# Four transformer layers on eight cores: the orthogonal factor made without its signs, plain fp32 in layer 0, and a new opening

## Chip, cores and metric

The kernel runs on the 8 cores of one Trainium2 chip. Each core takes 4 of the 32 sequences and works alone. The metric is the device time of the slowest core in microseconds, the median of several executions.

## What is computed

`x` is (32, 128, 144) and `cond` (32, 144). Four layers follow each other. Layers 0, 2 and 3 are attention with 16 heads of 9 and an MLP of 576 (in layer 3 four experts, two of them chosen by a gate). Layer 1 is a rotation that depends on the condition:

```python
# layer 0: adaLN from silu(cond), qkv, LayerNorm of q and k, softmax, proj, gelu MLP
x = x + g_msa * attention(...);  x = x + g_mlp * mlp(...)
# layer 1
U, _ = jnp.linalg.qr(P)                    # P is 144 x 64, the same for all sequences
R = expm(A(silu(cond) @ W.T + b))          # one skew 64 x 64 matrix a sequence
z = x @ U
x = x + (z @ R - z) @ U.T
# layers 2 and 3: like layer 0 without the norm of q and k; layer 3 with 4 experts
```

## The kernel before

**An order written by a planner.** Every piece of work is a *stage* with a position in `order()`. `plan()` plays the five engines through with assumed durations and writes down, for each engine, a fixed list of stages and the PSUM bank of each. Each engine then runs its list in order and waits on semaphores, so an instruction that waits holds up everything behind it on its engine. DMAs are issued by SyncE (SP). Where the planner expects a gap on TensorE (PE) it puts `hum` matmuls: 128x128 bf16 on the bits of the `eye` tile, with no use but to keep the engine active (line 1807).

**Layer 0, 2, 3.** A core has B = 4 sequences, taken in pairs `u` for attention and in groups `m` of two for the MLP. For each pair: statistics on VectorE (DVE) (`ln`), power -1/2 on GpSimd (POOL), normalised rows (`xh`), a transpose on PE (`xt`), scale and shift from the condition on ScalarE (ACT) and DVE into `FA` (`xe`), and `xs`. The matrix products are made of reduced-precision fp32 (fp32r): `xs` splits an operand into a rounded part (ACT copies, L1099 and L1101) and a remainder (DVE subtractions, L1436 and L1438; for the MLP L1188, L1190, L1542, L1544), and `mm_split` (L1793) adds four matmuls. Weights are split the same way: `wd` brings a piece of at most 577 columns to the staging tiles `SG`, `SGS`, `wt` rounds it on ACT (L1083, L1084), `wl` makes the remainder on DVE (L1403, L1404). In layer 0 `wc` first centres the q and k columns for each head. `WF[2]` is the same tile as `WF[0]`, so layer 2's MLP weights are not split before layer 0's last `up`.

**Layer 1, the factor chain.** U is made in 9 steps (t = 0 to 8) of panels of W = 8 columns. Partitions 0 to 63 carry the elimination of P, partitions 64 to 127 that of the factor whose pivots give the signs, one panel behind. In a step: `fo` (outer products on DVE, L1652 and L1659), `fw` (POOL copies the panel, L1029), `fd` (PE: L1986 and L1989 the column products, L1992 and L1994 the sums of `OP`), a copy to `EL` (DVE, L1666), then `fk`, 8 columns each of `PH` = pivot plus its comparison (L1684, from t = 1 on), reciprocal (L1687), product (L1693) and subtraction (L1697). Then `US` (L1705), transposes and updates (`fz`, `ft`, `fu`, DVE L1713 and L1719), and beside these the inverse roots on POOL (`fi`, L1036, L1040) and `fn` (PE L2036, ACT L1261) for the next step's lower half.

**Behind the chain.** `pq` makes Q^T Q, DVE makes `PW` = Q^T Q - 3I (L1730). After the last pivot (L1681) `fs` copies the pivots to 64 partitions by a matmul (L2042), DVE takes their signs into `SN` (L1724) and multiplies `PW` by them (L1726). `pu` (PE L2057 to L2059) makes `UT`, `U1`, `U2` from `PW`. Then for each group r of two sequences: `rxt` transposes x, `ru` = U^T x (L1958, L1959), `rz` to the single tile `ZT`, `rr` with `HS` = R - I (L1968), `rw`, `rv` with `UT` (L1975), `re` adds to x (DVE L1642). `HS` is ready since L1778 at the end of the squarings (`ef`).

**The opening.** SP issues qr, luc, condT, condR, eye, mod0, x, half, gqk in this order. PE waits for condT, condR and eye (`d_first`) before anything but `fd`, and POOL waits for half and gqk (`d_small`) before its first stage.

## Time and profile before

| | us |
|---|---|
| median of 3 runs (339.08 to 339.75) | 339.64 |
| profiled execution, its own time | 339.85 |
| span of its slowest core (core 6) | 338.0 |
| spans of all 8 cores | 328.7 to 338.0 |
| PE busy / DVE / ACT / POOL | 314.6 / 206.3 / 155.8 / 77.4 |
| `hum` matmuls on PE, busy | 105.9 of the 314.6 |

Times in the profile are from the start of the span. A row gives start and duration. "x" is a number of instructions. What stands in brackets is the idle time of the engine before the row and what ended it. A plain fp32 matmul shows as two records on PE.

### The profile page before, as it was taken

What the parts mean: (1) busy time and instruction counts of PE and PEld (TensorE: products, weight loads), DVE (VectorE), ACT (ScalarE), POOL (GpSimd) and SP (SyncE); (2) the same over time, 40 slices, a digit from 0 to 9 for tenths busy, and PEclk for the clock granted to TensorE, in tenths of its full rate; (3) what the DMA queues carried; (4) which work ended last, traced back from release to release, by engine and by line L of the source; (5) the groups of instructions that cost most, each with busy time, mean ns of one, the idle gap of its engine ahead of it and who ended that gap; (6) DMA issues with size and microseconds to landing.
All of it is one profiled execution on the core that took longest, in us unless ns stands there. A gap on an engine that the chain in (4) does not pass through costs nothing.

```text
span 338.0 us, 9056 instructions; the slowest of 8 cores (328.7 to 338.0 us)
## 1 busy us (share of the span) xinstructions
PE 314.6 (93%) x3674; PEld 271.6 (80%) x3674; DVE 206.3 (61%) x761; ACT 155.8 (46%) x360; POOL 77.4 (23%) x103
## 2 busy tenths in 40 slices
PE   2999999998999987999999899999999999899994
PEld 2695977987787976888878787889988878799994
DVE  2556853679859898858557877723565385433621
ACT  3225442536316045261454685580716635933830
POOL 3223139217207242123002100204111020020000
PEclk9999987699769999799999989999996997999999
DMA  4757431100002000000146520000000000000000
GB/s 104 209 171 188 154 90 38 43 2 2 0 2 65 3 3 3 0 3 2 51 122 185 143 59 2 0 2 3 3 2 2 0 2 2 1 2 2 17 2 17
DMA packets 9993, 14.37 MB, mean 43 GB/s; under 512 B 2418, under 2 KB 6349, under 8 KB 9824
## 3 DMA queue, kind: packets, MB, share of 16 engines
q1 hardware_dynamic: 9952, 13.80, 14.9%
q8 instruction: 29, 0.48, 0.6%
q14 instruction: 12, 0.10, 0.1%
HBM read 13.49 MB, written 0.31 MB: 41 GB/s over the span
## 4 chain that ended last, share of the span: by engine, by line
PE 62%; DVE 18%; issue 11%; ACT 5%; POOL 2%; DMA 1%; SPq 1%; POOLq 0%; DVEq 0%; ACTq 0%
PE p_S L1807 18%; PE p_B L1793 7%; PE p_B L1943 5%; DVE s_MX L1480 4%; PE p_B L1799 3%; PE p_B L1898 3%; PE p_B L2068 3%; DVE s_PH L1684 2%; PE p_B L1807 2%; DVE s_TM L1693 2%; DVE s_RC L1687 2%; DVE s_EL L1697 2%; PE p_B L1815 1%; PE p_B L1816 1%; PE p_B L1873 1%
## 5 line engine op out<-in xcount | busy, mean ns | idle before, releaser
L1807 PE MATMUL p_S<-s_eye 128*128 128x128 bf16 x1218 | 87.4, 235 | 7.8 <-DMA s_eye<-in_eye 6.5
L1807 PEld LDWEIGHTS p_S<-s_eye 128*128 128x128 bf16 x1218 | 80.6, 107 | 13.1 <-DMA s_eye<-in_eye 6.5
L1480 DVE TENSOR_REDUCE s_MX<-p_S 128x4 f32<-128x512 f32 x48 | 31.0, 684 | 1.9 <-PE p_S L1861 1.6
L1208 ACT ACTIVATE s_H<-p_B,s_pC 128x256 f32<-128x256 f32 (+1 forms) x49 | 22.4, 478 | 16.1 <-PE p_B L1793 15.7
L1943 PE MATMUL p_B<-s_pC,s_H 128*128 128x144 f32 (+1 forms) x220 | 29.1, 288 | 0.0
L1158 ACT ACTIVATE s_Pm<-p_S 128x1024 f32<-128x1024 f32 x24 | 24.1, 1024 | 9.2 <-PE p_S L1889 9.2
L1943 PEld LDWEIGHTS p_B<-s_pC,s_H 128*128 128x128 f32 (+1 forms) x220 | 27.5, 190 | 0.6 <-issue 0.3
L1036 POOL TENSOR_TENSOR s_IS<-s_RC,s_halfp 64x6 f32<-64x6 f32 (+1 forms) x16 | 16.4, 1023 | 49.5 <-DVE s_RC L1687 49.5
L1005 POOL TENSOR_TENSOR s_X<-s_X,s_GA 128x144 f32<-128x144 f32 x12 | 5.9, 488 | 88.5 <-DVE s_GA L1509 88.5
L1001 POOL TENSOR_TENSOR s_s<-s_s,s_half 128x32 f32<-128x32 f32 x4 | 21.7, 5429 | 9.0 <-DVE s_s L1448 9.0
L1799 PE MATMUL p_B<-s_eye,s_QK 128*128 128x128 f32 x144 | 22.1, 289 | 0.7 <-DVE s_QK L1490 0.5
L1684 DVE TENSOR_SCALAR s_PH<-s_EL,s_TH 128x1 f32<-128x1 f32 (+1 forms) x63 | 17.0, 270 | 3.7 <-POOL s_EL L1029 2.4
L1807 PE MATMUL p_B<-s_eye 128*128 128x128 bf16 x267 | 18.5, 231 | 0.7 <-ACT s_FA L1060 0.5
L1015 POOL TENSOR_TENSOR s_X<-s_X,s_GM 128x288 f32<-128x288 f32 x6 | 4.8, 795 | 62.0 <-DVE s_GM L1613 31.9
L1799 PEld LDWEIGHTS p_B<-s_eye,s_QK 128*128 128x128 f32 x144 | 16.3, 145 | 2.7 <-DVE s_QK L1490 0.9
L1807 PEld LDWEIGHTS p_B<-s_eye 128*128 128x128 bf16 x267 | 16.9, 104 | 1.6 <-DVE s_FA L1428 0.6
L1693 DVE SCALAR_TENSOR_TENSOR s_TM<-s_EL,s_RC 128x80 f32<-128x80 f32 (+13 forms) x63 | 16.4, 261 | 2.2
L1793 PE MATMUL p_B<-s_XMh,s_WFh 128*128 128x256 f32 x49 | 15.5, 317 | 0.0
L1622 DVE SCALAR_TENSOR_TENSOR s_CQ<-p_B,s_rw,s_CQ 128x144 f32<-128x144 f32 x14 | 4.5, 363 | 17.2 <-PE p_B L1943 17.2
L1861 PE MATMUL p_S<-s_KT,s_QT 27*128 27x128 f32 x192 | 13.9, 282 | 0.4 <-DVE s_MX L1480 0.4
L1697 DVE TENSOR_TENSOR s_EL<-s_EL,s_TM 128x80 f32<-128x80 f32 (+13 forms) x63 | 12.6, 200 | 2.2
L1793 PE MATMUL p_B<-s_XMs,s_WFs 80*128 80x256 f32 x49 | 13.9, 283 | 0.0
(293 smaller groups left out, 654.8 us busy)
## 6 DMA issues: line engine op xcount, KB each, us to landing
s_pC<-in_rotw SPq DMA_DIRECT2D x8, 256.0 KB, 3.7
s_SG<-in_main SPq DMA_DIRECT2D x6, 288.5 KB, 3.4
s_GATE<-gates SPq DMA_DIRECT2D x3, 576.0 KB, 3.8
s_pC<-in_pack SPq DMA_DIRECT2D x1, 1450.0 KB, 9.0
s_SGS<-in_mains SPq DMA_DIRECT2D x6, 180.3 KB, 4.2
s_pC<-in_mod SPq DMA_DIRECT2D x2, 432.0 KB
s_pC<-in_pack SPq DMA_DIRECT2D x2, 362.5 KB, 5.8
s_pC<-in_rott SPq DMA_DIRECT2D x8, 64.0 KB, 4.4
```

Source lines behind the costliest of these rows:

```text
L1001: e.tensor_tensor(s32[n % 2][:, 3, :], s32[n % 2][:, 2, :], half[:, :], ALU.pow).then_inc(SEM["n1p"], 1)
L1036: e.tensor_tensor(IS[:, c], RC[0:64, c], halfp[0:64, :].to_broadcast([64, n]), ALU.pow).then_inc(SEM["fi"], 1)
L1158: e.activation(Pm[n % 2][:, 1024 * half:1024 * half + 1024], bank["s2", i][:, :], ACT.Exp, scale=SCALE).then_inc(SEM["ex"], 1)
L1208: e.activation(hb[0:n, to, :], bank["up", i][0:n, 0:128 * G], ACT.Gelu_apprx_tanh, bias=b1[l][0:n, 5 * x + to:5 * x + to + 1]).then_inc(SE ...
L1480: e.tensor_reduce(MX[n % 2][:, 4 * q:4 * q + 4], bank["s1", (n, q // 2)][:, 512 * (q % 2):512 * (q % 2) + 512].rearrange("p (h k) -> p h k ...
L1684: link(e.tensor_scalar(PH[q, c:c + 1], x, TH[q, :], x, ALU.is_ge, ALU.add))
L1693: link(e.scalar_tensor_tensor(tm, E[q, k:k + 1, k + 1:W + 1].to_broadcast(size), RC[q, c:c + 1], E[q, k + 1:W + 3, k:k + 1].to_broadcast(s ...
L1697: e.tensor_tensor(x, x, tm, ALU.subtract).then_inc(SEM["fk"], 1)
L1793: r = e.matmul(o, x if swap else y, y if swap else x, start=(j == 0), stop=(j == 3))
L1799: r = e.transpose(bk[:, 128 * j:128 * j + 128], QK[n % NQK][:, c:c + 128].bitcast(F32), eye[:, :])
L1807: e.matmul(bk[:, 0:128], warm, warm, start=True, stop=True)
L1943: ins = e.matmul(bk[:, 256 * i2:256 * i2 + C], hb[0:n, c, 128 * t:128 * t + 128], w2[l][0:n, 5 * x + c, :], start=(c == 0), stop=(c == 4))
```

## The change

**The signs.** `PW` is now (Q^T Q)/2 - 3I/2 and waits for no pivot, so `pu` comes right behind `pq`. The signs are made from the last row of `PH` on one partition (`fs`, DVE), PE multiplies them by themselves (`fh`, an outer product of a 1x128 by a 1x64 row), and DVE multiplies `HS` by it. `ru` and `rz` no longer wait for signs. `ZT` has two tiles, one for each r. Only `rr` waits (`pqh`).

**Layer 0 in plain fp32.** No split of its weights and of its activations: weights land by DMA in their tiles, `mm_plain` makes two fp32 matmuls (128 and 17 rows) in place of four fp32r ones, `xs` and `mxs` are gone in layer 0. `WF[2]` has tiles of its own. `FA` and `FM` exist twice.

**The opening.** condT, condR and x are issued by ACT. POOL waits for half and gqk only at its first power. Gaps of PE that begin in the planner's first 8 us get no `hum`.

**Pivot and panel.** `PH` is made by `scalar_tensor_tensor` in place of `tensor_scalar`. In `fd` the column products stand ahead of the wait for `fo`.

```diff
-for l_, part_, width_ in ((0, "q", 432), (0, "f", FCOLS[0]), (2, "q", 432), (2, "f", FCOLS[2]), (3, "q", 432),
+for l_, part_, width_ in ((2, "q", 432), (2, "f", FCOLS[2]), (3, "q", 432), (3, "f", FCOLS[3])):
...
+                hums = 0 if gap[0] < QUIET else int((now - gap[0] - (HUM[1] if heads["pe"]["fh"] else HUMP)) / HUM[0] / slow)
...
-        WF[2], WQ[2] = WF[0], split_tiles("WQ", 2, 432)
+        WF[2], WQ[2] = split_tiles("WF", 2, FCOLS[2]), split_tiles("WQ", 2, 432)
...
         def scalar_program(e):
+            e.dma_start(condT1[:], a["condT"][0:128]).then_inc(SEM["d_first"], 16)
+            e.dma_start(condT2[:], a["condR"]).then_inc(SEM["d_first"], 16)
+            e.dma_start(X[:], a["x"].rearrange("b t c -> t b c")).then_inc(SEM["d_x0"], 16)
...
                 elif stage == "rz":
                     w.wait_ge(*at("ru", r))
-                    w.wait_ge(*at("ef", 0))
                     if r:
-                        w.wait_ge(*at("rr", r - 1))
-                    e.copy(ZT, bank["ru", i][:, 0:128 * G]).then_inc(SEM["rz"], 1)
+                        w.wait_ge(*at("e1", 7))
+                    e.copy(ZT[r], bank["ru", i][:, 0:128 * G]).then_inc(SEM["rz"], 1)
...
-                        link(e.tensor_scalar(PH[q, c:c + 1], x, TH[q, :], x, ALU.is_ge, ALU.add))
+                        link(e.scalar_tensor_tensor(PH[q, c:c + 1], x, TH[q, :], x, ALU.is_ge, ALU.add))
...
                 elif stage == "fs":
+                    w.wait_ge(*at("fr", NP, W - 1))
+                    e.tensor_scalar(SN[64:65, :].rearrange("p (a b) -> p a b", a=2), PH[64:65, W:W + D].unsqueeze(1).to_broadcast([1, 2, D]),
+                                    0.0, 0.5, ALU.is_ge, ALU.subtract).then_inc(SEM["fsn"], 1)
+                elif stage == "fh":
                     w.wait_ge("pq", 2)
+                    w.wait_ge(*at("ef", 0))
+                    w.wait_ge(*at("pqw"))
+                    e.scalar_tensor_tensor(HS[:, :, :], bank["fh", i][:, 0:D].unsqueeze(1).to_broadcast([128, NPAIR, D]), 4.0, HS[:, :, :],
+                                           ALU.mult, ALU.mult).then_inc(SEM["pqh"], 1)
...
+            def mm_plain(o, X_, W_, m, n, swap):
+                low = 32 if swap else 0
+                for j in range(2):
+                    x, y = X_[j][low:low + 17, m] if j else X_[j][:, m], W_[j][:, n]
+                    r = e.matmul(o, x if swap else y, y if swap else x, start=(j == 0), stop=(j == 1))
+                return r
...
                 elif stage == "fd":
-                    w.wait_ge("d_lu", 16)
-                    w.wait_ge(*at("fo", t))
+                    if t:
+                        w.wait_ge(*at("fe", t - 1))
+                    else:
+                        w.wait_ge("d_qr", 16)
                     if t < NP:
                         for h in range(3):
                             ins = e.matmul(v[0:64, :, W], AQ[:, h, :], AQ[:, h, W * t:W * t + W], start=(h == 0), stop=(h == 2))
...
+                    w.wait_ge("d_lu", 16)
+                    w.wait_ge(*at("fo", t))
...
                 elif stage == "pu":
-                    w.wait_ge("pqw", 3)
+                    w.wait_ge("pqw", 1)
```

## Rows read from the trace of the kernel before

**Rows 1.** The page's first line.

```profile
span 338.0 us, 9056 instructions; the slowest of 8 cores (328.7 to 338.0 us)
```

**Rows 2.** Timeline of DVE: opening, first panel, last pivot.

```profile
3.26 0.34 DVE L1652 TENSOR_TENSOR s_GATE<-s_GATE 64x192 f32<-64x192 f32 x1
...
11.59 0.23 DVE L1666 COPY s_EL<-p_B 64x72 f32<-64x72 f32 x1 [7.99 <-PE p_B L1992]
...
14.21 0.15 DVE L1687 RECIPROCAL s_RC<-s_EL 64x1 f32<-64x1 f32 x1
...
24.91 0.16 DVE L1705 TENSOR_TENSOR s_US<-s_EL,s_RC 64x8 f32<-64x8 f32 x1
...
163.71 0.28 DVE L1681 TENSOR_SCALAR s_PH<-s_EL,s_TH 64x1 f32<-64x1 f32 x1
```

**Rows 3.** Timeline of PE and POOL in the opening.

```profile
6.48 4.23 PE L1807 MATMUL p_S<-s_eye 128*128 128x128 bf16 x44 [6.48 <-DMA s_eye<-in_eye]
...
11.48 2.63 PE L1807 MATMUL p_S<-s_eye 128*128 128x128 bf16 x44
...
12.37 0.20 POOL L1029 COPY s_EL<-s_GATE 64x24 f32<-64x24 f32 x1 [8.91 <-DMA s_gqk<-in_gqk]
```

**Rows 4.** Busy time by stretch: PE, PEld, DVE, ACT, POOL, granted clock, DMA.

```profile
90.00:100.00 10.00, 10.00 (x93) 8.31 (x93) 6.02 (x26) 1.23 (x3) 0.49 (x1) 0.57 0.01 2
...
0.00:164.00 164.00, 151.26 (x1859) 125.59 (x1859) 115.80 (x498) 63.52 (x178) 54.56 (x66) 0.92 0.21 56
```

**Rows 5.** The same for `hum` alone: PE, PEld, granted clock, DMA.

```profile
0.00:164.00 164.00, 65.82 (x898) 61.06 (x898) 0.92 0.21 56
```

**Rows 6.** Groups by form on DVE, whole span: count, busy, mean ns.

```profile
L1684 DVE TENSOR_SCALAR s_PH<-s_EL,s_TH 128x1 f32<-128x1 f32 x56 | 15.1, 270 | 3.4 <-POOL s_EL L1029 2.4
...
L1403 DVE TENSOR_TENSOR s_WFl<-s_SG,s_WFh 128x577 fp32r<-128x577 f32 x6 | 4.6, 760 | 7.9 <-ACT s_WFs L1084 7.9
...
L1436 DVE TENSOR_TENSOR s_XAl<-s_FA,s_XAh 128x256 fp32r<-128x256 f32 x6 | 2.5, 416 | 3.5 <-ACT s_XAh L1099 3.5
...
L1693 DVE SCALAR_TENSOR_TENSOR s_TM<-s_EL,s_RC 128x8 f32<-128x8 f32 x7 | 1.6, 227 | 0.2
...
L1403 DVE TENSOR_TENSOR s_WQl<-s_SG,s_WQh 128x144 fp32r<-128x144 f32 x3 | 0.9, 297 | 0.0
```

**Rows 7.** Timeline of PE at the boundary ahead of panel 6.

```profile
123.58 0.34 PE L1986 MATMUL p_B<-s_GATE 64*64 64x8 f32 x3
...
123.95 0.36 PE L1992 MATMUL p_B<-s_GATE 64*64 64x64 f32 x3
```

**Rows 8.** Who DVE waited for from 0 to 164: us, times, longest.

```profile
DVE s_QK L1467 <- ACT s_QK L1129: 4.1, 1, 4.1
DVE s_SC L1772 <- ACT s_SC L1286: 4.0, 4, 1.5
```

**Rows 9.** The chain that ended last: start, length of a piece.

```profile
14.12 0.82 PE p_B L1815 x2
...
47.74 0.84 PE p_B L1793 x4
```

**Rows 10.** Timeline of PE: layer 0's first qkv.

```profile
44.71 0.47 PE L1793 MATMUL p_B<-s_WQh,s_XAh 128*128 128x432 f32 x1
```

**Rows 11.** The chain that ended last, behind the last pivot.

```profile
166.79 2.57 PE p_B L1793 x20
169.36 0.43 PE p_B L1958 x2
169.79 0.62 PE p_B L1959 x2
170.42 2.65 PE p_B L1943 x20
173.07 0.37 PE p_B L1968 x4
```

**Rows 12.** Timeline of DVE and POOL: x of both groups ready.

```profile
173.65 0.79 POOL L1015 TENSOR_TENSOR s_X<-s_X,s_GM 128x288 f32<-128x288 f32 x1 [12.67 <-DVE s_GM L1613]
...
176.11 0.30 DVE L1642 TENSOR_TENSOR s_X<-s_X,p_B 128x144 f32<-128x144 f32 x1
...
183.45 0.30 DVE L1642 TENSOR_TENSOR s_X<-s_X,p_B 128x144 f32<-128x144 f32 x1
```

More of the change, by code:

```diff
@@ L410, in advance @@
             if gap is not None and doing[e][1] == 0:
-                hums = int((now - gap[0] - (HUM[1] if heads["pe"]["pu"] else HUMP)) / HUM[0] / slow)
+                hums = 0 if gap[0] < QUIET else int((now - gap[0] - (HUM[1] if heads["pe"]["fh"] else HUMP)) / HUM[0] / slow)
                 hummed = gap[0] + hums * HUM[0] * slow
@@ L468, in plan @@
             s, k = doing[e]
-            if e == "sp":
+            moved = parts[e][s][k].table == "dma"
+            if moved:
                 queue = max(queue, now) + parts[e][s][k].size / RATE
             for x in parts[e][s][k].signals:
-                events.append(((queue + parts[e][s][k].land if e == "sp" else now + HOP[e]), count, e, x))
+                events.append(((queue + parts[e][s][k].land if moved else now + HOP[e]), count, e, x))
                 count += 1
@@ L554, in order @@
             put(s - 0.5, "pk", l, part)
-        for k, stage in enumerate(("wc", "wt", "wl")):
-            if stage != "wc" or j < 2:
-                put(s + 0.001 * k, stage, j)
+        for k, stage in enumerate(("wt", "wl")):
+            put(s + 0.001 * k, stage, j)
+    put(-29.5, "pk", 0, "q")
+    put(-2.5, "pk", 0, "f")
+    for j in range(2):
+        put(-29.0 + 0.01 * j, "wc", j)
     base = {0: -20.0, 2: 100.0, 3: BASE3}
@@ L567, in order @@
             put(p + 0.21 + 0.02 * k, "xe", 2 * u + k)
-        put(p + 0.3, "xs", u)
+        if l:
+            put(p + 0.3, "xs", u)
     chain = ("qkv", "v", "n1", "n2", "h1", "r1", "qt", "qe", "kt", "ke", "s1", "mx", "mq", "q2", "qf", "s2", "ex", "pv", "oe",
@@ L632, in order @@
     put(FIRST + FSTEP * NP - 0.5, "pq")
-    for k, stage in enumerate(("fs", "pu")):
+    put(FIRST + FSTEP * NP - 0.4, "pu")
+    for k, stage in enumerate(("fs", "fh")):
         put(FIRST + FSTEP * NP + 0.1 + k, stage)
@@ L760, in program @@
         XTM = split_tiles("XM", 0, 128 * G)
-        FA = (sb("FA1", [128, 256]), sb("FA2", [80, 256]))
-        FM = (sb("FM1", [128, 128 * G]), sb("FM2", [80, 128 * G]))
+        FAS = [(sb(f"FA1{i}", [128, 256]), sb(f"FA2{i}", [80, 256])) for i in range(2)]
+        FMS = [(sb(f"FM1{i}", [128, 128 * G]), sb(f"FM2{i}", [80, 128 * G])) for i in range(2)]
         RX = [(RW1[r][:, 0:128 * G], RW1[r][0:16, 128 * G:256 * G]) for r in range(NG)]
@@ L879, in high_twice, with fa_free, fm_free @@
             return both(n, KAT + HD, 0)[:, :, :, 0:2 * HD].rearrange("p w h (s d) -> p w h s d", d=HD)
+        U0 = B // 2
+        def fa_free(w, u):
+            if u >= 2 * U0:
+                w.wait_ge(*at("xsl", u - 2 - U0))
+            elif u >= 2:
+                w.wait_ge(*at("qkv", 2 * u - 3))
+        def fm_free(w, m):
+            if m >= NG + 2:
+                w.wait_ge(*at("mxsl", m - 2 - NG))
+            elif m >= 2:
+                w.wait_ge("up", UPS[m - 2, 0, 4])
         def x_ready(l, b):
@@ L1794, in mm_split @@
                 return r
+            def mm_plain(o, X_, W_, m, n, swap):
+                low = 32 if swap else 0
+                for j in range(2):
+                    x, y = X_[j][low:low + 17, m] if j else X_[j][:, m], W_[j][:, n]
+                    r = e.matmul(o, x if swap else y, y if swap else x, start=(j == 0), stop=(j == 1))
+                return r
             def turn(n, part, bk):
@@ L1967, in tensor_program @@
                         q = slice(64 * (b % 2), 64 * (b % 2) + 64)
-                        ins = e.matmul(bk[q, 128 * k:128 * k + 128], HS[q, b // 2, :], ZT[q, 128 * k:128 * k + 128], start=True, stop=True)
+                        ins = e.matmul(bk[q, 128 * k:128 * k + 128], HS[q, b // 2, :], ZT[r][q, 128 * k:128 * k + 128], start=True, stop=True)
                     ins.then_inc(SEM["rr"], 1)
@@ L2184, in layout @@
     a["luc"] = luc
-    a["i3"] = 3.0 * np.eye(D, dtype=f)
+    a["i15"] = 1.5 * np.eye(D, dtype=f)
     iu, ju = np.triu_indices(D, k=1)
```

143 lines of the change are left out of this document (80 added, 63 removed), and 2 rows, old and new, of the table gsc.

## Prediction

> **What bounds the kernel now.** I read the page's first line, then the busy time by stretch, the timelines of DVE, PE and POOL, and the chain that ended last. The busy shares mislead: PE is busy for 151.3 of the first 164 us [rows 4], but 65.8 of these are `hum` [rows 5], put where the planner saw nothing to do, so PE is not the bound. The chain of waits walks through these hums and says little of the first half. The timeline of DVE says more. The factor chain's first product is done at 3.60 (3.26 + 0.34), its next DVE step is at 11.59, its first reciprocal at 14.21, the first panel ends at 25.07, the last pivot at 163.99 (163.71 + 0.28) [rows 2]. Eight panels in 138.9 us are 17.4 each. DVE is busy for 115.8 of 164 us [rows 4] with 498 instructions; at some 0.03 us between two linked ones, an estimate from neighbouring rows, that is about 131. So the first half is a serial chain on an engine that is four fifths full of the chain and of layer 0 together, with waits between. Layer 0 itself begins its first qkv only at 44.71 [rows 10], and its last addition ends at 174.44 (173.65 + 0.79) [rows 12].
>
> Behind the last pivot PE does `pu`, then five `up` of layer 0 in 2.57 us, `ru` in 1.05, `dn` in 2.65, and `rr` only at 173.07 [rows 11]. x of the first two sequences is ready at 176.41 (176.11 + 0.30), of the other two at 183.75 [rows 12]. From 176.41 to the end at 338.0 [rows 1] there are 161.6 us of layers 2 and 3, which the change hardly touches. So the span is chain end + 12.4 + 161.6, and the question is what becomes of the first two.
>
> **The opening.** The reason for 3.60 to 11.59 is in PE's list: 44 hums stand ahead of `fd`, they wait for the eye tile until 6.48, and last 4.23 us [rows 3]. The new list has none before 8 us, and `fd` waits for nothing but its own inputs. The distance from the column products to the copy is about 1.3 us at a later boundary (123.58 [rows 7] to a copy at 124.88). I take 4.9 for the copy. POOL's copy of the panel, which waited for gqk until 12.37 [rows 3], comes right behind its memsets. With 0.8 for luc's landing the first reciprocal is at 6.0: -8.2 us. Bounds -6 and -9. The silu work of DVE, which lay ahead of 14.21, now falls into panel 0 (about 1.4 us), against a wait and one split that go; I keep its 10.9 us. The three DMAs that ACT issues cost nothing: ACT sat idle until 6.46 waiting for the same data; without that cover they would cost their issue, some 0.45 us each. SP loses ten staging DMAs of layer 0 and gets four; nothing waits for its queue at that time.
>
> The hums also brought the clock up. The first 44 take 96 ns each and the next 44 take 60 [rows 3], though the granted clock reads 1.00 there. Without them `fd` and the first condition matmuls (0.82 us each [rows 9]) may run at the lower of the two levels: four of these would be 3.3 us longer. They are not on the chain, and they may start some 5 us sooner than before; I price it at 0, at most +3. The Trainium skill, "TensorE: Matmul & The Clock Gate", section "What's actually happening", says that the throttled state is the default and that activity releases it. By that rule the opening would pay the 3 us; the hums' own durations agree with the rule, the recorded clock does not.
>
> **Pivots.** 63 `PH` (56 of 128 lanes, 7 of 64) at 0.270 [rows 6]. `scalar_tensor_tensor` on one column is not in the trace; its nearest row is that on 8 columns, 0.227 [rows 6]. 63 x 0.043 = -2.7. Bounds: 0 (it may cost the same) and -7.5 (down to the 0.15 of the reciprocal in rows 2).
>
> **Column products.** They take 0.37 us of PE (123.58 to 123.95) [rows 7] between `fo` and the copy, at eight boundaries: -3.0 if PE is free while DVE makes `fo`; 0 if other PE work stands there. I take all, as PE's list around it is mostly hum.
>
> **Layer 0 without splits.** Before 164 us DVE loses 3 pieces of 144 columns (six operations of 0.297), one of 577 (two of about 0.76), one of 63 (two of about 0.2), and six subtractions of activations at 0.416 [rows 6]: 6.2 us. Layer 2's MLP weights come in from behind the chain: 1.9. Net -4.3. Part of it was hidden where the chain waits for PE and POOL between panels; at three fifths, -2.6 (bounds 0 and -4.3). ACT loses some 7 us, which cost nothing directly but stood ahead of chain copies. Of waits of DVE such as 4.1 for `QK` and 4.0 for the squarings' copies [rows 8] I let 2 go: -2.0, bounds +3 (a new order makes its own) and -8.
>
> **Plain fp32.** A 432-column plain matmul is 0.82 us, the whole four-part qkv 0.84 [rows 9]. Two plain ones are 1.64: +0.8 for each of 4. An `up` goes from 0.51 (2.57/5) to about 1.05, which is `ru` (0.43 + 0.62), the same two kinds of matmul at 256 columns [rows 11]: +0.54 for each of 10. Together +8.6 us of PE, against 65.8 of hum that cover it. Where that cover is missing, the small matmuls of the chain queue behind a 1.64 us block. I count a fifth: +1.7 (bounds 0 and +8.6).
>
> Sum for the chain: -8.2 - 2.7 - 3.0 - 2.6 - 2.0 + 1.7 = -16.8. It ends at 147.2.
>
> **Behind the chain.** `pu`, `ru`, `rz` no longer wait for signs and lie before the last panel's end, hidden by its pivots. What is left: signs on DVE 0.2, `fh` 0.3, product with `HS` 0.3, `rr` 0.37 [rows 11], `rw` 0.5, `rv` 0.44, two `re` 0.6, and seven handovers of about 0.15: 4.0 us in place of 12.4. Bounds 3.5, and 12.4 if U is not ready. Extra `rr` work is none. The wait added to the DMA of GATE[3] and the new waits of layer 3's weights end before 160 us; these are needed only in layer 3.
>
> **Layer 0's end.** qkv no longer waits for the weight splits. Its activations were ready at about 31.5; with an opening some 5 us sooner the first qkv comes near 27, 18 us earlier. Layer 0 needs 129.7 us from there to its last addition (44.71 [rows 10] to 174.44 [rows 12]); DVE is fuller now, and part of its length is only waiting behind the chain. I expect 150 to 157. The second two sequences need 9.3 us more. So they come later relative to the first two than the 7.3 us of before; that may cost layer 2 about 2, against 1 that second `FA`/`FM` tiles and absent splits save: +1.
>
> Span: 147.2 + 4.0 + 161.6 + 1.0 = 313.8. The profiled execution took 1.85 more than its span, and was 0.2 above the median: 315.4. I say 315.
>
> **Rivals.**
> *Layer 0 ends last* (0.12). All of the 8.6 us lie on its path: 174.44 - 18 + 8.6 = 165.0. The second half is then at 174.3 in place of 183.75, and the span falls by 9.4 only: 330 us; with part of it, 322 to 330. For it: its attention comes in long PE blocks. Against: much of its length was waiting for DVE.
> *The panels keep their pace* (0.13). Only the opening helps, the chain ends at 155.8: 155.8 + 4.0 + 161.6 + 1.65 = 323. The same, 323 to 324, if U is late and only the panels gain. For it: DVE is already four fifths full, and a planner's order may land its stalls elsewhere.
> *More* (0.14). The 8.1 us of waits in rows 8 and all split work go, layer 0 is early enough: chain end near 138, 305 us or less, down to 298.
> *Slower* (0.04). The clock. PE's work in the first stretch without hum is 85.4 us at a granted clock of 0.92 [rows 4, 5], 78.6 at full clock, 87.2 with plain fp32. If the fall to 0.57 seen from 90 to 100 us [rows 4] spread over the stretch, PE would be the bound. Chain end + 4 must stay under 176.4, so from 4 us on there are 168 us for 87.2: it decides below a clock of 0.52. At 0.50 the span is about 345, the time 346.
>
> **How the numbers follow.** Main case 0.57, 307 to 322. The range 300 to 328 holds it, nearly all of the second rival, and most of the first and third; outside are about 0.15. About 0.2% is what a measurement of this kernel can tell from no change. Slower 0.04 is the clock; same 0.02 is a mixture of late layer 0 and late U; faster 0.94.
>
> **What would show it.** Right: copy to `EL` near 5, first reciprocal near 6; `PH` near 0.22; first qkv before 30; `pu` before the last panel ends; last pivot at 140 to 153; `rr` within 1.5 us of it. Wrong: a first panel that stretches as the opening's other work falls into it, panels still at 17 us, `up` of layer 0 behind the last pivot, or PE's granted clock well under 0.9 before 150 us.

## The result and the profile after

The changed kernel takes 353.64 us (median of 4 runs, 349.91 to 355.08) where the kernel before takes 339.36 (338.70 to 339.75): ratio 1.041, 95% interval 1.032 to 1.049. Predicted were 315, range 300 to 328. The sign was wrong, and it is the last rival, *Slower* (0.04), whose side it ended on, through a mechanism that the rival named only in half. The chip runs this program in a faster and a slower state; ratios and intervals compare runs of the faster one alone, and where too few of a kernel's runs were in it, no interval is given.

The page's first line, with the profiled execution's own time 352.8:

```profile
span 350.9 us, 7890 instructions; the slowest of 8 cores (339.5 to 350.9 us)
```

DVE's timeline, as in [rows 2]: start, duration, operation, idle before and what ended it.

```profile
4.24 0.35 DVE L1683 TENSOR_TENSOR s_GATE<-s_GATE 64x192 f32<-64x192 f32 x1 [0.91 <-DMA s_GATE<-in_qr]
8.61 0.17 DVE L1360 TENSOR_SCALAR s_ex<-s_ex 128x4 f32<-128x4 f32 x1 [4.03 <-ACT s_ex L1078]
...
11.73 0.14 DVE L1378 MEMSET s_QK<- 128x32 f32 x2 [1.58 <-ACT s_QK L1080]
11.79 0.19 DVE L1697 COPY s_EL<-p_B 64x72 f32<-64x72 f32 x1
...
12.84 0.15 DVE L1718 RECIPROCAL s_RC<-s_EL 64x1 f32<-64x1 f32 x1
...
19.97 0.16 DVE L1736 TENSOR_TENSOR s_US<-s_EL,s_RC 64x8 f32<-64x8 f32 x1
...
38.33 0.17 DVE L1736 TENSOR_TENSOR s_US<-s_EL,s_RC 128x8 f32<-128x8 f32 x1
...
60.78 0.22 DVE L1715 SCALAR_TENSOR_TENSOR s_PH<-s_EL,s_TH 128x1 f32<-128x1 f32 x1
...
179.51 0.28 DVE L1712 TENSOR_SCALAR s_PH<-s_EL,s_TH 64x1 f32<-64x1 f32 x1
```

The first two panels end 5 us sooner than before (20.13 against 25.07, 38.50 against 43.31). Then 22.3 us pass between the end of panel 1 and the first `PH` of panel 2, and the last pivot is 15.8 us later than in [rows 2]. PE's timeline in that stretch:

```profile
11.24 1.60 PE L1858 MATMUL p_B<-s_Pm,s_sT 128*4 128x432 f32 x2 [5.45 <-DMA s_Pm<-in_mod]
...
29.83 1.79 PE L1836 MATMUL p_B<-s_WQ,s_FA 128*128 128x432 f32 x2
31.55 1.80 PE L1836 MATMUL p_B<-s_tails,s_FA 17*128 17x432 f32 x2
...
37.80 1.60 PE L1858 MATMUL p_B<-s_pC,s_sT 128*4 128x432 f32 x2
...
40.86 1.81 PE L1836 MATMUL p_B<-s_WQ,s_FA 128*128 128x432 f32 x2
...
44.33 1.02 PE L2066 MATMUL p_B<-s_eye,s_EL 128*8 128x128 f32 x6
...
48.76 0.60 PE L2076 MATMUL p_B<-s_eye,s_US 128*8 128x128 f32 x2
...
72.11 3.49 PE L1850 MATMUL p_S<-s_eye 128*128 128x128 bf16 x31
```

`fz` (L2066) has its input at 37.84 and starts at 44.33, behind a condition pair and a qkv; `ft` (L2076) stands behind another qkv, `fu` behind another condition pair. Each plain qkv takes 3.45 us (29.83 to 33.28), where the prediction has 1.64, and a condition matmul takes 1.53 us, where [rows 9] has 0.82: PE is at the lower of its two levels (1.2 GHz), from the opening to 80 us. Hums say the same: 31 in 3.49 us are 113 ns each, against 60 in the second group of [rows 3]. The stretches, columns as in [rows 4], and in the second fence the first 164 us for `hum` alone, as in [rows 5]:

```profile
40.00:60.00 20.00, 20.00 (x86) 10.34 (x84) 5.38 (x20) 5.63 (x18) 9.86 (x7) 1.00 0.17 54
0.00:164.00 164.00, 150.29 (x1254) 102.89 (x1255) 100.46 (x450) 57.74 (x157) 53.79 (x62) 0.91 0.23 59
```

```profile
0.00:164.00 164.00, 27.03 (x328) 24.23 (x328) 0.91 0.23 59
```

From 40 to 60 us PE is busy without a gap and DVE for 5.4 us. The recorded clock reads 1.00, which the durations contradict; the text goes by the durations. The Trainium skill, "TensorE: Matmul & The Clock Gate", section "Seeing it yourself", warns that the recorded clock events have been seen to be unreliable, and this trace agrees. Hums are 27.0 us of PE's 150.3; they were 65.8 of 151.3. So PE was busy with other work for 123.3 us in place of 85.4, part of it at half speed. The cover that the prediction counted on had been turned into work.

Who DVE waited for up to 164 us (us, times, longest), as in [rows 8]: first this kernel, then the same wait in the kernel before, and the pivot's price, as in [rows 6]:

```profile
DVE s_GATE L1744 <- PE p_B L2089: 18.1, 5, 8.2
```

```profile
DVE s_GATE L1713 <- PE p_B L2026: 2.0, 1, 2.0
DVE s_GATE L1713 <- PE p_B L2029: 1.5, 3, 0.5
```

```profile
L1715 DVE SCALAR_TENSOR_TENSOR s_PH<-s_EL,s_TH 128x1 f32<-128x1 f32 x56 | 12.1, 217 | 1.3
```

Behind the last pivot, PE, DVE and POOL, as in [rows 11] and [rows 12]:

```profile
185.31 3.53 PE L1999 MATMUL p_B<-s_pC,s_H 128*128 128x144 f32 x20
188.69 0.60 PE L2014 MATMUL p_B<-s_pC,s_U 128*128 128x256 f32 x2
...
191.34 0.44 PE L2024 MATMUL p_B<-s_ZT,s_HS 64*64 64x128 f32 x4
```

```profile
182.52 0.29 DVE L1760 SCALAR_TENSOR_TENSOR s_HS<-p_B,s_HS 128x128 f32<-128x128 f32 x1 [2.48 <-PE p_B L2102]
...
193.42 0.52 DVE L1673 TENSOR_TENSOR s_X<-s_X,p_B 128x144 f32<-128x144 f32 x2 [1.62 <-PE p_B L2031]
...
199.07 0.52 DVE L1673 TENSOR_TENSOR s_X<-s_X,p_B 128x144 f32<-128x144 f32 x2 [0.32 <-PE p_B L2031]
```

```profile
189.42 1.24 POOL L1042 TENSOR_TENSOR s_X<-s_X,s_GM 128x288 f32<-128x288 f32 x1 [12.67 <-DVE s_GM L1644]
```

The signs are in `HS` at 182.81, 3.0 us behind the pivot. But `dn` of layer 0 (L1999) stands ahead of `ru` in PE's list, layer 0's last addition ends at 190.66, and x of the first two is ready at 193.94: 14.2 us behind the pivot, where 4.0 were predicted and 12.4 were there before. x of the other two is ready at 199.59 (before: 183.75), and from there to the end it is 151.3 us (before: 154.3): the time is lost ahead of layer 2.

### The profile page after: what moved, and what is told of

Read it like the earlier page. It is cut to its first block, busy times and chain, and to the rows that moved or that the text cites. A ratio compares the mean times of both kernels' runs of the same rounds, so it can differ in the third digit from the quotient of the medians.

```text
span 350.9 us, 7890 instructions; the slowest of 8 cores (339.5 to 350.9 us)
## 1 busy us (share of the span) xinstructions
PE 327.2 (93%) x3117; PEld 257.5 (73%) x3117; DVE 196.8 (56%) x743; ACT 150.7 (43%) x342; POOL 79.9 (23%) x103
## 4 chain that ended last, share of the span: by engine, by line
PE 72%; issue 10%; DVE 8%; ACT 4%; POOL 2%; DMA 2%; SPq 0%; POOLq 0%; ACTq 0%; DVEq 0%
PE p_S L1850 12%; PE p_B L1836 8%; PE p_B L1999 5%; PE p_B L1828 5%; PE p_B L1842 4%; PE p_B L1850 3%; PE p_B L1947 3%; PE p_B L2128 3%; DVE s_MX L1508 3%; PE p_S L1938 2%; PE p_B L2167 2%; PE p_S L1910 2%; PE p_B L1922 2%; PE p_B L1859 2%; DMA s_eye<-in_eye 2%
## 5 line engine op out<-in xcount | busy, mean ns | idle before, releaser
L1850 PE MATMUL p_S<-s_eye 128*128 128x128 bf16 x737 | 55.1, 239 | 0.8 <-ACT s_Pm L1185 0.5
L1850 PEld LDWEIGHTS p_S<-s_eye 128*128 128x128 bf16 x737 | 49.9, 109 | 6.7 <-issue 2.6
L1999 PE MATMUL p_B<-s_pC,s_H 128*128 128x144 f32 (+1 forms) x220 | 30.6, 297 | 0.0
L1999 PEld LDWEIGHTS p_B<-s_pC,s_H 128*128 128x128 f32 (+1 forms) x220 | 29.2, 200 | 0.1
L1028 POOL TENSOR_TENSOR s_s<-s_s,s_half 128x32 f32<-128x32 f32 x4 | 22.3, 5578 | 12.4 <-DVE s_s L1476 12.4
L1842 PE MATMUL p_B<-s_eye,s_QK 128*128 128x128 f32 x144 | 24.0, 307 | 0.7 <-DVE s_QK L1495 0.7
L1910 PE MATMUL p_S<-s_KT,s_QT 27*128 27x128 f32 x192 | 15.2, 306 | 0.9 <-DVE s_MX L1508 0.9
L1850 PE MATMUL p_B<-s_eye 128*128 128x128 bf16 x191 | 15.6, 252 | 0.2 <-ACT s_FM L1090 0.2
L1910 PEld LDWEIGHTS p_S<-s_KT,s_QT 27*128 27x128 f32 x192 | 12.2, 207 | 4.5 <-issue 2.5
L1938 PE MATMUL p_S<-s_QT,s_KT 29*128 29x128 f32 x192 | 14.9, 308 | 0.6 <-DVE s_MX L1508 0.4
L1938 PEld LDWEIGHTS p_S<-s_QT,s_KT 29*128 29x128 f32 x192 | 12.0, 209 | 4.0 <-issue 2.9
L1850 PEld LDWEIGHTS p_B<-s_eye 128*128 128x128 bf16 x191 | 14.2, 115 | 0.9 <-issue 0.5
L1715 DVE SCALAR_TENSOR_TENSOR s_PH<-s_EL,s_TH 128x1 f32<-128x1 f32 (+1 forms) x63 | 13.7, 217 | 1.5
L1947 PE MATMUL p_B<-s_Pm,s_VA 128*32 128x128 f32 x352 | 14.4, 314 | 0.0
```

The source lines that it names most:

```text
L1028: e.tensor_tensor(s32[n % 2][:, 3, :], s32[n % 2][:, 2, :], half[:, :], ALU.pow).then_inc(SEM["n1p"], 1)
L1842: r = e.transpose(bk[:, 128 * j:128 * j + 128], QK[n % NQK][:, c:c + 128].bitcast(F32), eye[:, :])
L1850: e.matmul(bk[:, 0:128], warm, warm, start=True, stop=True)
L1910: ins = e.matmul(bk[:, c:c + 128], QT[n % NT][q, j, :], KT[n % NT][q, j, :], start=True, stop=True)
L1938: ins = e.matmul(bk[:, c:c + 128], KT[n % NT][q, j, :], QT[n % NT][q, j, :], start=True, stop=True)
L1947: ins = e.matmul(bk[32 * r:32 * r + 32, 128 * j:128 * j + 128], VA[n % NVA][:, h, :], Pm[n % 2][:, 512 * r + 128 * j:512 * r + 128 * j + 1 ...
```

## Theories and experiments

Theory A: the opening without hums leaves PE at the lower level, and this alone makes layer 0 slow. Theory B: the plain fp32 work of layer 0 is the cost, by its length and because the clock is not held by it. Theory C: the new order by the planner and the DMAs of the opening. Theory D came up with the second set of runs: hums are missing between 20 and 75 us, and plain work would hold the clock once it is up. All ratios are against the kernel before, run beside each kernel, with a 95% interval.

**Hums back in the opening (A).**

```diff
+        k = steps["pe"].index(("fd", (0,))) + 1
+        for j in range(60):
+            steps["pe"].insert(k, ("hum", (9000 + j,)))
```

> The changed kernel in its own order, with 60 hums put behind the first fd in PE's list (they start when the eye tile has landed, near 8.3 us, and last some 6.5 us at 107 ns each, so that the condition matmuls follow them directly). Nothing else differs. Theory A (the opening without hums leaves PE at the lower level, and layer 0's work then runs at half speed until about 79 us): the condition pair shrinks from 1.60 to 0.82 us each, the two plain matmuls of the first qkv from 3.45 to about 1.7 us, the third panel begins some 20 us sooner, last pivot near 155 to 162, time 325 to 335 us. Theory B (the dense plain fp32 work of layer 0 keeps PE slow or full by itself, whatever stands in the opening): qkv pairs stay at 3.45 us, the time stays at 350 or grows by the 3 us of the hums. Theory C (the planner's order and the DMAs of the opening cost the time): PE's durations halve but the panels keep their pace, the time falls by less than 5 us.

353.9 us, 1.036 (1.022 to 1.050). PE's timeline:

```profile
10.37 5.00 PE L1850 MATMUL p_S<-s_eye 128*128 128x128 bf16 x60 [3.61 <-DMA s_eye<-in_eye]
15.30 0.89 PE L1858 MATMUL p_B<-s_Pm,s_sT 128*4 128x432 f32 x2
...
20.26 0.99 PE L2066 MATMUL p_B<-s_eye,s_EL 128*8 128x128 f32 x6 [1.62 <-DVE s_EL L1728]
...
31.91 1.79 PE L1836 MATMUL p_B<-s_WQ,s_FA 128*128 128x432 f32 x2
```

The hums bring the clock up for the condition matmuls, and it is gone again at 20.26, behind 1.6 us without work (L2066 takes 0.99, and 0.61 at the upper level). Here the granted clock is recorded, at 0.50 to 0.54 from 20 to 80 us. Theory A falls.

**The same without waiting for the eye tile.** 30 hums ahead of `fd` and 60 behind it, on a tile of ones written by POOL.

```diff
+            e.memset(WARM[:], 1.0).then_inc(SEM["z_warm"], 1)
...
+                    e.matmul(bank[stage, i][:, 0:128], WARM[:].bitcast(mybir.dt.bfloat16), WARM[:].bitcast(mybir.dt.bfloat16), start=True, stop=True)
```

> The changed kernel in its own order; 30 hums ahead of the first fd and 60 behind it, on a tile of ones that POOL writes as its first instruction, so they need no DMA and can start near 1 us. Theory A: PE is at the upper level before the condition matmuls as soon as the hums have run; time as with 60 hums behind fd or up to 2 us better, 323 to 335 us. If what the hums multiply (a tile of ones in place of the eye tile's bits) matters for the clock, this run stays slow where the other does not. Theory B: 350 us or more in both.

354.0 us (349.6 to 355.7). They start at 0.93, the condition matmuls run at 0.82 us from 11.55, and the first qkv takes 3.45 us as before. Same answer, and ones serve as well as the eye tile.

**The kernel before, without its first 88 hums.**

```diff
+        k = next(j for j, s in enumerate(steps["pe"]) if s[0] == "ma")
+        steps["pe"] = [s for j, s in enumerate(steps["pe"]) if s[0] != "hum" or j > k]
```

> The kernel before in its own order, with the 88 hums ahead of its first condition matmul removed and nothing else. Theory A: it falls into the same hole as the changed kernel: condition pairs at 1.6 us, the four-part qkv at about 1.7 in place of 0.84, until some dense stretch of hums; time 345 to 360 us. Theory B: the clock comes up as soon as other hums of its list run (58 stand right behind the condition matmuls), and the time is 330 to 342 us, since the copy to EL can come at 5 us.

342.2 us (338.6 to 342.4) beside 340.4, without an interval. The condition matmuls take 1.6 us, then the 58 hums behind them take 5.5 us, and by 23.3 us the clock is up (L2068 takes 1.03). An opening without hums does not make the 14 us.

**The chain's part alone**: signs as an outer product, `pu` ahead of the last pivot, `PH`, column products, on the kernel before, with an order of the planner's own.

```diff
+                    link(e.scalar_tensor_tensor(PH[q, c:c + 1], x, TH[q, :], x, ALU.is_ge, ALU.add))
...
+                    e.matmul(bk[:, 0:D], SN[64:65, :], SN[64:65, 0:D], start=True, stop=True).then_inc(SEM["pq"], 1)
```

> The kernel before with the chain's part of the change alone: signs as an outer product behind the last pivot, PW without signs, pu ahead of it, two tiles for rz, PH by scalar_tensor_tensor, column products ahead of the wait for fo. Layer 0 keeps its fp32r splits, the opening its hums. By the steps of the prediction: -2.7 for PH, -3.0 for the column products, -8.4 behind the chain: 339.4 - 14.1 = 325 us. If a new order by the planner eats part of it (the rival in which the panels keep their pace): 328 to 334. With theory A this is faster than the changed kernel by 20 us or more.

344.2 us, 1.0145 (1.005 to 1.024): slower, where 325 was expected. DVE and POOL:

```profile
161.63 0.28 DVE L1682 TENSOR_SCALAR s_PH<-s_EL,s_TH 64x1 f32<-64x1 f32 x1
...
165.99 0.30 DVE L1643 TENSOR_TENSOR s_X<-s_X,p_B 128x144 f32<-128x144 f32 x1 [1.40 <-PE p_B L1980]
...
169.01 0.30 DVE L1643 TENSOR_TENSOR s_X<-s_X,p_B 128x144 f32<-128x144 f32 x1 [2.71 <-PE p_B L1980]
...
182.62 0.30 DVE L1643 TENSOR_TENSOR s_X<-s_X,p_B 128x144 f32<-128x144 f32 x1
```

```profile
173.49 0.79 POOL L1017 TENSOR_TENSOR s_X<-s_X,s_GM 128x288 f32<-128x288 f32 x1 [0.63 <-DVE s_GM L1614]
```

Behind the pivot the step works in part. The first sequence is ready at 166.29, 4.4 us behind the pivot's end (161.91); the second waits for a product that stands behind five `up` of layer 0 on PE, and is ready at 169.31. So it is 7.4 us for the two, where 4.0 were predicted and 12.4 were there before. But layer 0's last addition still ends at 174.28 (before: 174.44), and the last x is ready at 182.92 (before: 183.75). Layer 2's second half starts when layer 0 lets it.

The rest is lost at the end of the kernel. From the last x it is 159.2 us to the end of the slowest core (before: 154.3), and the clock falls there in layer 3. The stretch from 280 to 300 us in this run and in the kernel before, columns as in [rows 4]:

```profile
280.00:300.00 20.00, 20.00 (x160) 17.72 (x158) 6.94 (x30) 11.33 (x19) 0.49 (x1) 0.55 0.01 1
```

```profile
280.00:300.00 20.00, 18.66 (x203) 16.72 (x201) 9.09 (x35) 13.69 (x24) 0.49 (x1) 0.93 0.01 2
```

Four of the eight cores have this fall (granted clock 0.55 to 0.61), and they are the four slowest (339.9 to 342.1 us); the other four have 0.99 or 1.00 and end at 328.3 to 335.7. So of a gain of 7.1 us for the first two sequences 0.8 are left for the last two, and a loss of 4.1 at the end.

**Hums ahead of the first qkv (D)**, 60 of them, inserted at k.

```diff
+        k = steps["pe"].index(("qkv", (0,)))
```

> The changed kernel in its own order, with 60 hums put directly ahead of its first qkv in PE's list (opening as in the changed kernel, without hums). The earlier runs showed that hums in the opening bring the clock up and that it is lost again by 20 us, before layer 0's first qkv. Theory D (what is missing is a dense stretch of hums between 20 and 75 us; once up, layer 0's plain work holds the clock): the two plain matmuls of each qkv fall from 3.45 to about 1.7 us, the scores and transposes behind them run at full speed, panel 2 starts at 48 to 54 us in place of 60.8, and the time falls to 325 to 340 us. Theory B (plain fp32 matmuls and 4-column work don't hold the clock): the first qkv or two are fast, then the clock falls again while PE stays busy, and the time stays within 345 to 355 us.

346.8 us, 1.026 (1.016 to 1.035).

```profile
31.59 5.52 PE L1850 MATMUL p_S<-s_eye 128*128 128x128 bf16 x60
36.95 0.94 PE L1836 MATMUL p_B<-s_WQ,s_FA 128*128 128x432 f32 x2
37.82 0.99 PE L1836 MATMUL p_B<-s_tails,s_FA 17*128 17x432 f32 x2
...
50.25 1.85 PE L2128 MATMUL p_B<-s_sT,s_pC 128*128 128x4 f32 x8
```

Now a qkv takes 1.8 us. Plain qkvs and condition pairs follow without a gap to 49 us, and the clock falls again behind them (L2128 takes 1.85, 1.03 at the upper level). Hums give 7 us back and the clock does not stay. This is not peculiar to plain fp32: in the kernel before it falls in the same place behind split qkvs and condition matmuls, and comes back after 49 hums at 59.76.

```profile
54.40 1.85 PE L2068 MATMUL p_B<-s_sT,s_pC 128*128 128x4 f32 x8
```

**Everything but one part.** First the changed kernel with the old opening, then all of the change but plain fp32.

```diff
-QUIET = 8000
+QUIET = 0
```

(condT, condR and x are issued by SP again, and POOL waits for half and gqk at its start.)

> The changed kernel with the opening of before: condT, condR and x issued by SP, POOL waits for half and gqk at its start, and the planner may put hums into the first 8 us. Plain fp32 in layer 0, the signs as an outer product, PH and the column products stay as changed; the planner makes its own order. Theory B (plain fp32 in layer 0 is what costs): it stays at 345 to 355 us, with the clock at the lower level for long stretches before 100 us. If the opening is what costs: 330 to 342 us.

```diff
+QUIET = 8000
...
+            e.dma_start(X[:], a["x"].rearrange("b t c -> t b c")).then_inc(SEM["d_x0"], 16)
```

> The kernel before with the chain's part of the change (signs, PH, column products) and the new opening, but with layer 0 in split fp32r as before: everything but the plain fp32. Theory B: no long stretch at the lower level beyond the opening, time 335 to 345 us, as the chain's part alone (344.2). If the opening is what costs, it stands near the changed kernel, 350 us or more. If the opening's gain is real once the plain fp32 is gone, 335 us or less.

The old opening gives 357.3 us, 1.051 (1.044 to 1.057); without plain fp32 it is 339.7 us, 0.998 (0.996 to 1.001). That makes a square:

| | fp32r, split | plain fp32 |
|---|---|---|
| chain's part, old opening | 344.2 | 357.3 |
| chain's part, new opening | 339.7 | 353.6 |

Plain fp32 costs 13.1 and 13.9 us, the new opening gains 4.5 and 3.7. (Each of the four has an order of its own by the planner, so an order's part is in these differences.) Between the profiled executions of the lower row, the last x is 18.8 us later with plain fp32 (199.59 against 180.80), and the part behind it 6.3 us shorter (151.3 against 157.6), since the kernel without plain fp32 has the fall of the clock in layer 3 as well (0.64 from 280 to 300 us). In the kernel of 339.7 the planner had put 56 hums ahead of the first qkv, since the splits made it late, and they do what the 60 of the run before did:

```profile
36.26 5.87 PE L1813 MATMUL p_S<-s_eye 128*128 128x128 bf16 x56
41.94 0.44 PE L1799 MATMUL p_B<-s_WQh,s_XAh 128*128 128x432 f32 x1
```

**Two terms in the order of before.** The planner sees the old instructions, so the order is that of the kernel before, and only the built kernel has the new `PH` and `fd`.

```diff
+        NEW.append(1)
...
+                        link((e.scalar_tensor_tensor if NEW else e.tensor_scalar)(PH[q, c:c + 1], x, TH[q, :], x, ALU.is_ge, ALU.add))
```

> The kernel before with its own order kept exactly (the planner sees the old instructions), and only PH by scalar_tensor_tensor and the column products ahead of the wait for fo. This measures two terms of the prediction without a new order: -2.7 and -3.0, so the last pivot 5.7 us sooner on a core with the same clock, and the first x of layer 2 with it. If the end follows the chain, 334.5 us; if layer 0's last addition sets the start of layer 2's second half (rival 'Layer 0 ends last'), 337 to 340 us and the last pivot still 3 to 6 us sooner.

334.3 us, 0.9845 (0.981 to 0.989): faster than both kernels. But one of the two terms is empty. PE at the boundary ahead of panel 7 and the two DVE rows that bound it (134.40 to 136.60 are 2.20 us; before, 136.92 to 139.12, 2.20 too):

```profile
134.92 0.45 PE L1808 MATMUL p_S<-s_eye 128*128 128x128 bf16 x5
135.31 0.34 PE L1992 MATMUL p_B<-s_GATE 64*64 64x8 f32 x3
```

```profile
134.40 0.35 DVE L1653 TENSOR_TENSOR s_GATE<-s_GATE 64x192 f32<-64x192 f32 x1
...
136.60 0.22 DVE L1667 COPY s_EL<-p_B 128x72 f32<-128x72 f32 x1
```

The column products come when PE has done the projection and five hums that stand ahead of them, 0.9 us behind the start of `fo`. At all seven boundaries the distance from `fo` to the copy is the same as before within 0.05 us.

**DVE's list in the opening** (on the kernel of 339.7).

```diff
+        first = [("init", ()), ("fo", (0,)), ("fd", (0,)), ("fk", (0, 0)), ("fk", (0, 1)), ("silu", ()), ("fk", (0, 2)), ("fk", (0, 3)),
+                 ("ln", (0,)), ("fk", (0, 4)), ("zero", ()), ("fk", (0, 5)), ("fk", (0, 6)), ("wc", (0,)), ("fk", (0, 7))]
+        steps["dve"][:len(first)] = first
```

> The kernel with all of the change but plain fp32 (chain's part and new opening), and DVE's list at the start rewritten: the copy to EL and the first two columns stand ahead of silu, and the memset of QK behind the fifth column. In the run before, DVE waited 4.0 us for silu's input and 1.6 us for QK ahead of that copy, which came at 12.1 with its input ready at 7.2. If the list of DVE is why the opening gained 1.4 us in place of 8.2: copy at 7.3 to 7.5, first reciprocal near 7.8, panel 0 ends near 16 to 17 in place of 19.8. Whether the end follows: 335 to 337 us if the chain still sets it, 338 to 341 if layer 0 and PE's clock do.

336.9 us, 0.9915 (0.989 to 0.995). Over the eight cores the first reciprocal comes at 6.1 to 7.5 in place of 12.1 to 14.1, and panel 0's `US` at 15.2 to 16.4 in place of 18.8 to 20.7.

**Many hums in the changed kernel.**

```diff
+        for t, (stage, many) in enumerate(((("qkv", (0,)), 60), (("xt", (2,)), 30), (("qkv", (2,)), 30), (("ft", (1,)), 30),
+                                           (("mo", (2,)), 30), (("kt", (0,)), 30), (("s1", (0, 0)), 30))):
```

> The changed kernel in its own order, with 60 hums ahead of the first qkv and groups of 30 at six more places before layer 0's first scores, so that PE does hums between its plain fp32 blocks from 32 to 65 us. It adds some 13 to 18 us of PE work at the upper level. If plain fp32 costs mainly by letting the clock fall: qkv, conditions and transposes at their full-clock durations up to 70 us, last pivot at 160 to 168, time 335 to 343 us. If its own length costs (PE blocks of 1.64 us in front of the chain), the hums only add: 348 us or more with PE's durations short.

345.5 us, 1.019 (1.011 to 1.025). The clock holds (0.91 and 0.97 in 40 to 60 and 60 to 80 us), and the time is 1.3 us better than with 60 hums, with intervals that overlap. Of 14 us, hums give 8 back. What the rest is this run does not show; the work's own length and that of the hums are candidates.

**DVE's list and 60 hums ahead of layer 0's first transposes**, and then **three more groups of 30**.

```diff
+        k = steps["pe"].index(("xt", (0,)))
```

> The kernel of the run with DVE's list rewritten, and 60 hums ahead of layer 0's first transposes (near 27 us), where PE ran at the lower level until 40 us in the kernel without plain fp32. If the clock of that stretch costs time there as well: the condition pairs behind the hums take 0.8 in place of 1.6 us, layer 0's last addition comes 2 to 5 us sooner, time 332 to 337 us. If PE is not what that stretch waits for: same as without them, within 1 us, or up to 3 us slower.

```diff
+ (("e1", (2,)), 30), (("ma", (3, 0)), 30), (("qt", (0,)), 30)
```

> The kernel with the chain's part, the new opening, DVE's list rewritten and 60 hums ahead of the first transposes (334.0), with three more groups of 30 hums ahead of the third rotation product, of the last condition matmuls and of the first q transpose. If the falls of the clock between 40 and 80 us set the slowest core, all eight cores run at the upper level there and the time is 328 to 332 us. If not, the hums only add PE time: 334 to 338 us.

334.0 us, 0.981 (0.976 to 0.985), and 337.5, 0.988 (0.982 to 0.994). The first group pays 3 us (336.9 to 334.0), here without any plain fp32, so the clock has a price of its own. The further ones give nothing; whether they cost 3.5 us is open, as the intervals touch.

**Layer 0's products in one pass.** First with an order of the planner's own, then with exactly that of the changed kernel, then this with 60 hums ahead of the first qkv.

```diff
+                    x, y = x.bitcast(mybir.dt.bfloat16)[:, 1::2], y.bitcast(mybir.dt.bfloat16)[:, 1::2]
                     r = e.matmul(o, x if swap else y, y if swap else x, start=(j == 0), stop=(j == 1))
```

> The changed kernel in its own order, with the two plain fp32 matmuls of each of layer 0's qkv and up products made in bf16 from the upper halves of the same words: the same number of matmuls with the same shapes, one pass each. This changes layer 0's arithmetic (its products carry bf16 operands); nothing else is left out. If plain fp32 costs by its own length and what it does to the clock: each qkv pair takes 0.4 to 0.8 us, layer 0's last addition comes 8 us sooner or more, time 335 to 345 us. If the order made without the splits is what costs, PE's length is not, and the time stays at 348 to 354 us, with PE waiting or the clock at the lower level all the same until 75 us.

344.9 us (338.9 to 346.6), no interval; the planner had seen the shorter matmuls and made another order, with 49 hums at 48 us, so the expectation's "in its own order" was not met. The next two keep the order.

> The changed kernel with exactly its order (stages, banks and hums), and layer 0's qkv and up products made in bf16 from the upper halves of the same words (this changes layer 0's arithmetic, nothing is left out): a qkv pair has 1.0 us in place of 3.45 at the lower level. If the length of the plain work is the cost, the 10 us that the four qkv lose between 31 and 51 us come off panel 2's start (60.8 to about 51) and the time is 338 to 345 us. If the order is the cost: 348 us or more. The clock should stay at the lower level until hums run, as in the changed kernel, since nothing else changed on PE.

> The same with 60 hums ahead of the first qkv. Hums alone gave 6.8 us to the changed kernel (353.6 to 346.8). If length and clock are two separate costs, this gives the sum of both gains: 331 to 339 us. If they are one cost (long blocks at half speed), it is no better than the better of the two alone, within 3 us.

340.5 us, 1.003 (0.998 to 1.007), and 341.4, 1.006 (1.002 to 1.010). PE of the first of the two:

```profile
31.16 0.52 PE L1839 MATMUL p_B<-s_WQ,s_FA 128*128 128x432 bf16 x1
31.61 0.54 PE L1839 MATMUL p_B<-s_tails,s_FA 17*128 17x432 bf16 x1
...
38.14 1.02 PE L2069 MATMUL p_B<-s_eye,s_EL 128*8 128x128 f32 x6
```

PE is still at the lower level, the order is the same, and `fz` starts at 38.14 in place of 44.33. The first `PH` of panel 2 is at 52.05 in place of 60.78. With the plain matmuls and the run with hums this is the second square:

| order of the changed kernel | no hums added | 60 ahead of the first qkv |
|---|---|---|
| plain fp32 | 353.6 | 346.8 |
| one pass (bf16) | 340.5 | 341.4 |

In one and the same order the length is worth 13.1 us, as much as plain fp32 costs in the first square. The 60 hums are worth 6.8, but only as long as the length is there: for the most part both remove the same cost, long blocks at half speed in front of the chain. The square does not show what a clock that holds would give to short blocks, since in its last run PE was back at the lower level at 43.06 (a condition matmul took 1.60 again). Theory B in this form stands; D fails, since the clock fell again behind plain work. An order (C) need not change for the 13 us. It may have a smaller part: with one pass the last x is ready at 184.76, 4.0 us later than in the kernel of 339.7 (180.80).

**The new opening in the order of before**, by hand, with `PH` and `fd`.

```diff
+        want = [("fd", (0,)), 60, ("ma", (0, 0)), ("ma", (0, 1)), 30, ("e1", (0,)), ("mo", (0,)), ("e1", (1,)), 15, ("fz", (0,)), 8, ("ft", (0,))]
```

(A number is that many hums; DVE's list as above, DMAs as in the change.)

> The kernel before in its own order (the planner sees the old instructions), with PH by scalar_tensor_tensor, the column products ahead of the wait for fo, and the new opening put into that order by hand: condT, condR and x issued by ACT, POOL's wait moved, fd ahead of the hums, 60 hums behind it, 45 in place of 93 between the condition matmuls and the first transposes of the panel, the copy to EL and two columns ahead of silu on DVE. It stands against the same kernel with the old opening (334.3). By the prediction's term the chain is 6 to 9 us sooner; if the end follows in part: 327 to 332 us. If layer 0 sets the end: 332 to 336, with the last pivot 4 us or more sooner all the same.

332.2 us, 0.977 (0.970 to 0.984), the lowest median of all. DVE and PE:

```profile
6.94 0.15 DVE L1697 RECIPROCAL s_RC<-s_EL 64x1 f32<-64x1 f32 x1
...
15.78 0.16 DVE L1715 TENSOR_TENSOR s_US<-s_EL,s_RC 64x8 f32<-64x8 f32 x1
```

```profile
22.27 0.61 PE L2024 MATMUL p_B<-s_eye,s_EL 128*8 128x128 f32 x6
```

Panel 0 is ready at 15.94, and PE takes its transposes at 22.27, behind rotation products and hums. So 9 us at the chain's start are 2 us at the end (334.3 to 332.2, with intervals that overlap).

## Why the prediction was wrong, step by step

**The miss in its parts.** 315 was predicted and 353.6 measured, 38.6 us more. The chain's part alone was to give 14.1 us and took 4.9 instead: 19 us of the miss. Plain fp32 was to cost 1.7 and cost 13.1 to 13.9: 12 us. The opening was to give 8.2 and gave about 4. The last 3 us are not assigned. So the forecast would have failed without plain fp32 too: all of the change but that stands at 339.7.

**What bounds the kernel.** Right for before; false for after. "PE is not the bound" held because 65.8 us were hums. The change took work off DVE (196.8 us in the whole span, 206.3 before) and put it on PE (123.3 us without hums in the first 164, 85.4 before, a part of it only because PE ran at half speed), so the bound moved.

**The opening (-8.2).** Mis-sized: the first reciprocal gained 1.4 us, the first panel's end 4.9, the time about 4. The step "I take 4.9 for the copy" looked at PE's list and left out DVE's: silu's wait (4.03) and the memset's (1.58) stand ahead of the copy, and qr landed 1 us later (4.24 against 3.26). With DVE's list changed the reciprocal was at 6.1 to 7.5, so about 6 was to be had.

**The clock ("I price it at 0, at most +3").** This is the step that failed first. The observation was there, the hums of [rows 3] at 96 ns beside a recorded 1.00, and the price was taken only for the opening. The question was what would bring the clock up afterwards. Before, PE had 58 hums behind the condition matmuls and 70 ahead of the transposes of the second pair (without the first 88, the 58 alone brought it up); with PE's work ready early, the planner saw no gap and put none. The lower level then lasted to 80 us.

**Plain fp32 (+1.7, bounds 0 and +8.6).** The term that was mis-sized most in the changed kernel: 13.1 to 13.9 us, above its upper bound. Its mechanism was written down ("the small matmuls of the chain queue behind a 1.64 us block"), but the block is 3.45 us at the lower level, two of them and two condition pairs stood in one boundary, and the share of a fifth assumed a cover of hums that the same work consumed.

**Pivots (-2.7).** The price was right: 217 ns a pivot, 227 was taken. **Column products (-3.0).** Wrong in the order of before, where nothing beyond 0.05 us a boundary was measured: the text said "0 if other PE work stands there", and hums are such work, as PE's list is in order. **Layer 0 without splits (-4.6 with the waits).** DVE lost its work, but the waits of L1744 alone came to 18.1 us, where L1713, the same addition, had 3.5 before. The term let waits fall by 2.0 and had +3 as its bound.

**Behind the chain (12.4 to 4.0).** The signs cost little, as predicted (in `HS` 1.1 us behind the pivot in the kernels without plain fp32), and `pu` and `ru` lay ahead of the last pivot in the kernels without plain fp32. But the 4.0 left out what else stands on PE: it was 7.4 us for the first two sequences with layer 0's `up` between them (169.31 - 161.91), and 14.2 in the changed kernel with `dn` in front. The gain did not reach the end in either. *Layer 0 ends last* (0.12) describes this: x of the last two sequences waits for layer 0's last addition, which the chain's part left at 174.3. The prediction gave the first two sequences 161.6 us to the end and let the others follow; where the first two came 7.1 us sooner and the others 0.8, the end was not sooner.

**Layer 0's end (150 to 157 expected).** Wrong. Its first qkv came at 29.83, near the 27 that was forecast, but its last addition at 190.66: 160.8 us in place of the 129.7 that were carried over. Without plain fp32 it was 130.2 us (41.94 to 172.17), but then the first qkv came only 2.8 us sooner than before.

**161.6 us that "the change hardly touches".** Where the clock falls there is part of it, and the prediction left that out. From the last x to the end the profiled executions took 154.3 us before, 151.3 with the change and 159.2 with the chain's part alone.

**The rival Slower (0.04).** It asked for a mean clock under 0.52 over 168 us. What happened was half speed for 75 us in which the chain's boundaries lay behind PE; averages over 164 us hid that a stretch decides by itself. The recorded mean of 0.91 would even have spoken against it. Of the signs that it listed for "wrong", `up` of layer 0 behind the last pivot and a panel far over 17 us came, and by the durations, though not by the record, so did the low clock. Of those for "right", `PH` near 0.22, the first qkv before 30 and `pu` before the last panel's end came too: they did not tell the outcome.

**What stays open.** `PH` alone should give 3.3 us (63 x 0.053), and the kernel with it in the order of before gave 5.3. On cores with the same granted clock (0.963) the last pivot was 4 us sooner and the span equal (329.0 against 329.3), while its slowest core had 0.953 where the slowest before had 0.939. How much of the gain is the chain and how much is where the falls of the clock now lie was not separated. Nor was tried what the signs' part gives in the order of before, or a change of order alone: the loss of the chain's part is seen in its order, and what of it the order makes is not shown.

## What to carry to other kernels

Filler work that holds the clock is not free cover. Before trading work on one engine for work on PE, take the filler out of PE's busy time stretch by stretch, and ask at each serial boundary what will stand ahead of the chain's small matmuls, at the slower of the two levels. When an operand becomes ready earlier, ask which gap closes, and what that gap was doing. A term such as "this instruction may go earlier" is worth nothing until every engine's list between it and its reader is read, DVE's as well as PE's. And a change to a planned kernel is two changes: try the edit in the old order first. Here two edits in the old order gave 1.5%, and the same two with the signs in a new order lost 1.4%.
